# Eleven input tensors of a macaron layer laid into one DRAM tensor

## The edit

All inputs of a core stand in one DRAM tensor of 128 rows, one for each partition. A row holds that partition's part of every input, in the order of `LAYOUT`: 8,724 float32, which is 34,896 bytes. The host puts it together. The sizes of the parts of a row are 2,048 B for each group of x and for fk, fr and fv, 80 B for small, and 4,096 B for each of k, q, v, g and o. The transfers, their order, their destinations and sizes are those of before; only the DRAM side of each is now a stretch of columns of `all`.

```diff
+LAYOUT = ["x0", "small", "fk", "fr", "x1", "fv", "x2", "k", "q", "v", "x3", "g", "o"]
...
-    x_d = nc.dram_tensor("x", [NG, P, Z, D], F32, kind="ExternalInput").ap()
-    w_d = {n: nc.dram_tensor(f"w_{n}", [P, k, m], F32, kind="ExternalInput").ap() for n, (k, m) in wshape.items()}
     SMALL = 2 * KT + PT + H + PT
-    small_d = nc.dram_tensor("small", [P, SMALL], F32, kind="ExternalInput").ap()
+    sizes = {"small": SMALL, **{f"x{g}": Z * D for g in range(NG)}, **{n: k * m for n, (k, m) in wshape.items()}}
+    all_d = nc.dram_tensor("all", [P, sum(sizes[n] for n in LAYOUT)], F32, kind="ExternalInput").ap()
+
+    def laid(n):
+        at = sum(sizes[m] for m in LAYOUT[:LAYOUT.index(n)])
+        return all_d[:, at:at + sizes[n]]
+
+    x_d = [laid(f"x{g}").rearrange("p (z d) -> p z d", z=Z) for g in range(NG)]
+    w_d = {n: laid(n).rearrange("p (k m) -> p k m", k=k) for n, (k, m) in wshape.items()}
+    small_d = laid("small")
...
-            sp.dma_start(X[:, 0, :], x_d[0, :, 0, :]).then_inc(s_x0[0], 16)
+            sp.dma_start(X[:, 0, :], x_d[0][:, 0, :]).then_inc(s_x0[0], 16)
...
-            act.dma_start(X[:, 1, :], x_d[0, :, 1, :]).then_inc(s_x0[1], 16)
+            act.dma_start(X[:, 1, :], x_d[0][:, 1, :]).then_inc(s_x0[1], 16)
             act.dma_start(small[:, :], small_d).then_inc(s_small, 16)
...
-    shared = {n: turned(w) for n, w in weights.items()}
+    shared = {n[2:]: turned(w).reshape(P, -1) for n, w in weights.items()}
     shared["small"] = small
-    maps = [dict(shared, x=np.ascontiguousarray(x[b].reshape(T // GT, Z, P, D).transpose(0, 2, 1, 3))) for b in range(B)]
+
+    def laid_out(b):
+        groups = x[b].reshape(T // GT, Z, P, D).transpose(0, 2, 1, 3).reshape(T // GT, P, Z * D)
+        pieces = dict(shared, **{f"x{g}": groups[g] for g in range(T // GT)})
+        return np.ascontiguousarray(np.concatenate([pieces[n] for n in LAYOUT], axis=1))
+
+    maps = [{"all": laid_out(b)} for b in range(B)]
```

## The program it belongs to

```python
def ffn(x, W_r, W_k, W_v, mu_r, mu_k):
    x_prev = concat([zeros(B, 1, C), x[:, :-1, :]], axis=1)
    xr = mu_r * x + (1.0 - mu_r) * x_prev
    xk = mu_k * x + (1.0 - mu_k) * x_prev
    r = sigmoid(xr @ W_r)
    return r * (square(relu(xk @ W_k)) @ W_v)

def attn(x, W_Q, W_K, W_V, W_g_w, W_g_b, W_O, decay_log):   # 8 heads of 64
    q, k, v = phi(x @ W_Q.T), phi(x @ W_K.T), x @ W_V.T     # phi = elu + 1
    gamma = sigmoid(decay_log)
    for t in tokens:                                         # a scan
        S = gamma * S + outer(k_t, v_t)
        z = gamma * z + k_t
        y_t = (S . q_t) / (z . q_t + 1e-6)
    gate = sigmoid(x @ W_g_w.T + W_g_b)
    return (y * gate) @ W_O.T

x = x + 0.5 * ffn(layernorm(x), ...)      # B = 8, T = 1024, D = 256
x = x + attn(layernorm(x), ...)
x = x + 0.5 * ffn(layernorm(x), ...)
```

## The kernel as it stood

| | |
|---|---|
| time, 3 runs | 135.81 us median (135.8 to 135.88) |
| profiled execution: span of the slowest core (core 2) | 135.0 us |
| profiled execution: its own time | not recorded apart from the three runs |
| spans of the eight cores | 132.8 to 135.0 us |
| PE, PEld busy | 128.5 us (95%), 119.1 us (88%) |
| DVE, ACT, POOL busy | 108.3 (80%), 96.0 (71%), 68.7 us (51%) |
| granted TensorE clock, mean of core 2 | 1.000 |
| HBM read, written | 4.47 MB, 1.05 MB |
| DMA packets | 10678, 10.27 MB |

### Its profile

The page is one execution under the profiler, slowest core; times in us unless marked ns, Lnnn a source line. Parts: engine busy times, 40 slices in busy tenths (PEclk is TensorE's granted clock), DMA queues, the critical chain, the costliest instruction groups (busy, mean ns, idle before and its releaser), DMA issues.

```text
span 135.0 us, 4714 instructions; the slowest of 8 cores (132.8 to 135.0 us)
## 1 busy us (share of the span) xinstructions
PE 128.5 (95%) x1786; PEld 119.1 (88%) x1786; DVE 108.3 (80%) x251; ACT 96.0 (71%) x195; POOL 68.7 (51%) x104
## 2 busy tenths in 40 slices
PE   6979999899999999999999999999999999999990
PEld 6968886899998999879999899798979899999990
DVE  0748897999799969926899858949989996898972
ACT  3259999999899780698446535583979818889930
POOL 5206049550780355981885297519919296324420
PEclk9999999999999999999999999999999999999999
DMA  4999930000203302252213530242303000000413
GB/s 124 175 279 311 325 110 7 2 0 0 58 24 75 86 0 63 73 138 67 59 31 83 128 86 2 61 118 64 77 5 83 4 5 0 0 0 5 140 52 121
DMA packets 10678, 10.27 MB, mean 76 GB/s; under 512 B 1312, under 2 KB 9248, under 8 KB 10656
## 3 DMA queue, kind: packets, MB, share of 16 engines
q1 hardware_dynamic: 10368, 9.84, 27.1%
q10 hardware_dynamic: 288, 0.14, 0.4%
HBM read 4.47 MB, written 1.05 MB: 41 GB/s over the span
## 4 chain that ended last, share of the span: by engine, by line
PE 66%; DVE 3%; issue 3%; ACT 3%; DMA 3%; POOL 2%; SPq 1%; DVEq 0%; POOLq 0%; ACTq 0%
PE ring L995 54%; DMA yt<-raw_ 3%; PE ps_num L1169 3%; PE ps_qk L1131 2%; PE ps_num L1141 2%; PE ring L1031 2%; PE ring L1191 2%; SPq L400 1%; ACT xn_b L572 1%; POOL qd L480 1%; PE ring L1200 1%; DVE S L916 1%; DVE fout L849 1%; POOL Sd L541 1%; ACT vv L717 1%
## 5 line engine op out<-in xcount | busy, mean ns | idle before, releaser
L541 POOL TENSOR_TENSOR Sd<-S,power 128x260 f32<-128x260 f32 x14 | 9.5, 682 | 14.4 <-DVE S L916 14.4
L783 DVE BATCH_NORM_STATS2 bn<-X 128x6 f32<-128x256 f32 x24 | 9.0, 415 | 3.5 <-DMA X<-x 3.3
L1019 PE MATMUL ps_num<-blank 128*128 128x128 f32 x54 | 9.2, 343 | 1.1 <-DVE blank L739 1.1
L488 POOL TENSOR_TENSOR yl<-yg,yh 128x512 fp32r<-128x512 f32 (+1 forms) x6 | 7.3, 1214 | 5.2 <-ACT yh L724 5.2
L530 POOL TENSOR_TENSOR rs<-ve,m_half 128x2 f32<-128x2 f32 x12 | 8.4, 699 | 2.9 <-DVE ve L793 2.2
L1019 PEld LDWEIGHTS ps_num<-blank 128*128 128x128 f32 x54 | 8.8, 254 | 1.1 <-DVE blank L739 1.1
L528 POOL TENSOR_TENSOR ve<-mv,ln_eps 128x2 f32<-128x2 f32 x10 | 1.9, 194 | 15.3 <-DVE mv L789 15.0
L686 ACT ACTIVATE ex_k<-ring 128x512 f32<-128x512 f32 x8 | 4.7, 593 | 6.3 <-PE ring L995 6.3
L916 DVE TENSOR_TENSOR S<-Sd,ring 128x260 f32<-128x260 f32 x14 | 5.9, 420 | 4.0 <-POOL Sd L541 3.2
L703 ACT ACTIVATE gate<-ring,half_b 128x256 f32<-128x256 f32 x16 | 6.6, 471 | 3.5 <-PE ring L995 3.3
L891 DVE STREAM_TRANSPOSE raw_<-phi_k 128x512 f32<-128x512 f32 x8 | 8.6, 1091 | 0.1
(11 more groups left out here) (156 smaller groups left out, 445.5 us busy)
## 6 DMA issues: line engine op xcount, KB each, us to landing
kt<-raw_ SPq DMA_DIRECT2D x16, 128.0 KB, 2.6
yt<-raw_ SPq DMA_DIRECT2D x24, 64.0 KB, 2.1
out<-X SPq DMA_DIRECT2D x8, 128.0 KB, 2.2
X<-x SPq DMA_DIRECT2D x3, 256.0 KB, 7.6
xn_f<-xn_f SPq DMA_DIRECT2D x12, 64.0 KB, 2.2
phi_k<-w_k SPq DMA_DIRECT2D x1, 512.0 KB, 8.5
phi_q<-w_q SPq DMA_DIRECT2D x1, 512.0 KB, 10.7
qd<-w_v SPq DMA_DIRECT2D x1, 512.0 KB, 11.5
```

The costliest lines, as they stand in the source:

```text
L488: eng.tensor_tensor(in_blocks(yl[c % 2], half), yg[:, :, cols_of(half)].rearrange("p n (d t) -> p n d t", t=ROWS), in_blocks(yh[c % 2], ha ...
L541: pool.tensor_tensor(Sd[:, :, :], S[n % STATES][:, :, :], power[:, :, HALF:HALF + 1].to_broadcast((P, PT, V1)), ALU.mult).then_inc(s_Sd, 1)
L783: last = dve.bn_stats(bn[:, at_, z, :], X[:, Z * g + z, :])
L1019: pe.matmul(ps_num[:, 0, 0:P], blank[:, :], blank[:, :], start=True, stop=True)
```

## A guess before measuring

TensorE, busy 128.5 of 135.0 us in one fixed order, was taken to bound the kernel, with early input reads delaying it. Reads about 5% longer add 0.3 us: 135.8 + 0.3 = 136.1 us, range 135.2 to 136.9.

## Measured

Run time stayed within half a per cent, up by 0.22%.

Over 20 runs of each, the changed kernel took 136.06 us as median (135.81 to 136.8) and the kernel before 135.80 us. The ratio is 1.0022, with a 95% interval of 1.0013 to 1.0030: 0.3 us slower. Two later comparisons, in other sessions, gave 1.0011 (0.9992 to 1.0029) and 0.9986 (0.9952 to 1.0021), neither of which shows a difference in the time; they stand with the experiments. The inputs laid together are ten (x, eight weights and the small tensor), not eleven as the title has it.

What follows compares the result with a forecast made beforehand.

Steps and rivals of the forecast that it cites:

- the term: Speed of the DRAM reads up to 9.2 us, which TensorE's fixed order hangs on; 0.3 us lost.
- The guess: Scattered, unevenly aligned pieces take about 5% longer over 5.9 us between first landing and second group's: 0.3 us.
- each us of it passes in full to the end: TensorE works through one fixed order, so each us of slower reads up to 9.2 us delays the end in full.
- The rival: Pitch spreads crowded small tensors; second group of x lands at least 0.7 us earlier, time 135.1 us; faster 0.34.
- The slow start: Between 3.4 and 6.7 us the DMA engines are near fully busy yet move 175 GB/s, against 311 to 325 later.

Runs made afterwards that it cites:

- the loads alone: Kernel without computation, SyncE repeating the loads in four layouts; mean round: separate tensors 17.72 us, one contiguous tensor 18.11, uneven rows 17.79, even rows 17.01.
- thirteen tensors: The same inputs as separate contiguous tensors, with x in four, loaded without any computation; a round of 4.5 MB took 17.72 us as mean.

## Afterwards

### Why the forecast of 136.1 us came out right, and what it had wrong

The forecast was that nothing on the engines changes, that the reads of the new layout take about 5% longer, that in the first 10 us this passes in full to the end, and that 0.3 us is lost: 136.1 us. Measured were 136.06 us and a ratio of 1.0022 (1.0013 to 1.0030) over 20 runs.

The main cause: the reads of the new layout take longer. Averaged over the cores, the last input lands at 20.1 us in place of 18.9 us, and the inputs that hold up the engines near 9 us, the second group of x and the weight fv, land 0.4 and 0.55 us later (8.8 in place of 8.4 us, and 9.7 in place of 9.2 us). These are means of three executions after and two before. The two before differ by 0.6 us in the last landing and by 0.4 us in the other two, so the lateness of the last input stands clear of the scatter, and that of the other two less so. The product that waits for the second group through VectorE starts at 10.04 in place of 9.84 us, and from there to the end both kernels take 120.7 to 120.9 us. On two chips where both kernels ran side by side, the mean of the eight cores' spans rose by 0.13 +- 0.06 and 0.19 +- 0.03 us.

**Where the term lies: right.** The inputs that are waited for are those of the first 10 us. Time less slowest span is 1.80 to 1.81 us before and 1.80 to 1.85 us after, so no more than 0.04 us lies outside the spans.

**What makes the reads longer: half right.** The guess named scattered and unevenly aligned pieces. The uneven starts carry most of it, as far as one execution of each form tells. With the same rows padded by 176 B, so that every piece starts on a multiple of 256 B, the last input landed at 19.13 in place of 20.34 us and the second group at 8.59 in place of 8.92 us on one chip, and the mean span was 0.18 us shorter (0.19 - 0.01); the times did not differ, 136.28 us median for both. Beside the kernel before, these even rows measured 1.0002 (0.9992 to 1.0013) and 0.9982 (0.9954 to 1.0010), so scatter alone costs no time that can be told. With the loads alone, over and over, uneven rows cost 0.62 us more per round of 17.0 us than even ones. The padding also widens the pitch from 34,896 to 35,072 B; no run parts pitch from starts. The Trainium skill, page "DMA: Bandwidth & Descriptors", section "How a descriptor splits into AXI transactions", says that a descriptor which starts off a 256 B boundary opens with a transaction from the boundary below and pays for the unused bytes. Counted in transactions, a 2 KB piece would need nine for eight and a 4 KB piece seventeen for sixteen, an estimate of 12 and 6% from that page; counted in the bytes fetched, on average 120 more, it is 6 and 3%, likewise an estimate. The sign agrees with the traces here, and the loads alone measured 3.6%.

**That each us of it passes in full to the end: wrong.** The forecast read this from one core that waited 0.74 us for the second group, the slowest core of an unusually slow execution. In both traces of the kernel before six of the eight cores did not wait for that group at all, so on those a later landing first uses up slack. The group landed 0.4 us later, the product behind it started 0.2 us later, and the mean span rose by 0.13 and 0.19 us. The last input landed 1.2 us later, and the time from that product to the end rose by 0.04 us on average (120.74 and 120.78 us).

**Its size: near, in part by luck.** The guess of 5% rested on no measurement. The whole load took 6.5% longer (1.2 of the 18.1 us from the first issue to the last landing before), and the landing that mattered came 0.4 us later, where 0.3 us was forecast. A larger delay and a partial passing on came out near the sum of a smaller one that passes on in full. The difference of the medians in the first session, 0.26 us, agrees with 0.3 us more closely than the 0.13 and 0.19 us of the mean span.

**The rival, that a pitch spreads the reads and saves 0.7 us: wrong.** Its 135.1 us lay outside the forecast's own range. The slow start is not cured: 95 and 183 GB/s in the first two slices of 3.4 us, against 124 and 175 before. Something near it may hold: the spread of the eight spans within a run is 0.22 to 0.29 us with rows, even or uneven, and 0.29 to 0.34 us before. On one of the two chips with both kernels it is 0.29 us for each; on the other 0.22 against 0.34 us, 0.31 us without two executions of the kernel before, of 137.3 and 137.85 us. As the slowest core is the time, this would pay back part of the later landing, and there the changed kernel measured 0.9986 (0.9952 to 1.0021), on the first 1.0011 (0.9992 to 1.0029). That the layout evens out the cores is not shown beyond this.

**What stays open.** Thirteen tensors with the very rows and uneven starts of the change also read more slowly, the last input at 19.41 against 18.57 us. But they measured 1.0006 (0.9994 to 1.0017) with the mean span up by only 0.03 +- 0.03 us. In their one trace the second group landed only 0.11 us later than in the kernel before, which would explain it; the changed kernel itself was not run beside them. And why one tensor with contiguous pieces is slower than separate ones (1.0038 and 1.0065, with a spread of up to 0.67 us and waits for x of 1.75 and 1.86 us on single cores) is not explained. Its last input is not late (18.80 and 19.02 us). In its second profiled execution VectorE and ScalarE waited longer for x and fv on single cores, and on the slowest core TensorE's granted clock fell to 0.50 for 3 us after such a wait. That where a tensor lies in memory, relative to those of the other cores, plays a part is only argued.

### What to carry to other kernels

How inputs lie in DRAM matters only as far as a load is waited for. Here all reads together ended 1.2 us later and the average core 0.13 to 0.19 us later. So compare the landing of each input over all cores before the time of the kernel, and count on how many cores an engine waits for it; the slowest core of one profile can mislead, as it did here. If inputs share a tensor, let each part of a row start on a multiple of 256 B: 176 bytes of padding took back, on one chip, 1.2 us of the last landing and 0.18 us of the mean span, though nothing of the median time. With eight cores look at the mean and at the spread of their spans apart, as a layout can make the average core slower and the slowest no slower.

### What the runs showed of the hardware

- The same 4.5 MB per core, in rows whose pieces of 1 to 4 KB start on multiples of 16 B, had landed at 19.7 to 20.3 us of the span; with every piece on a multiple of 256 B, at 19.1 us; from separate contiguous tensors, at 18.6 and 19.2 us.
- Thirteen tensors with the uneven rows each, on the chip with 18.6 us for the separate contiguous ones, took until 19.4 us.
- In the loads alone, rows at a pitch of 35,072 B, read 1 to 4 KB at a time, were no slower than contiguous tensors (-0.22 us per round, with an error of 0.09 to 0.19 us).
- One tensor with contiguous pieces was the slowest of four layouts in the loads alone (+0.56 us per 4.5 MB against thirteen tensors, with an error of 0.16 to 0.19 us), and the whole kernel measured 1.0038 and 1.0065 with it. In the whole kernel its last input landed at 18.8 and 19.0 us, with waits of up to 1.86 us for an early input on single cores.
- Issued by all eight cores at once, the loads from thirteen tensors took 19.0 us in the first round and 16.4 us in the seventeenth, those from even rows 18.2 us in the fourth and 15.9 us in the twentieth, while the cores drifted apart (spans of 343.7 to 371.5 us at the end). Whether the drift is the reason was not tested.
- After TensorE had idled 2.11 us for an input, its granted clock was 0.50 for 3 us on one core and six products took 2.89 us in place of 1.56 us; on another core of the same execution an idle time of 2.22 us left it at 1.00.
- The kernel before took 135.8, 136.1, 136.3 and 136.3 us as median in four sessions: more between sessions than the change is worth.
